# Expert units of the last graph: two pairs of PSUM banks for the up-projections, issued two units ahead

## The chip, the cores and the metric

The kernel runs on one core of one Trainium2 chip. The metric is the device time of one execution in microseconds (us). TensorE (PE) multiplies into PSUM, a memory of eight banks of 128 x 512 float32 values here; VectorE (DVE), ScalarE (ACT) and GpSimd (POOL) are the other compute engines, and SyncE (SP) issues most DMAs. Each engine works through its own queue in order, and semaphores hold one engine until another has done something.

## The reference

Eight graphs of 1024 nodes with 128 features. Layer norm, then three rounds of a gated graph network (a dense 1024 x 1024 adjacency matrix times the features, then a GRU cell), then a residual add, a second layer norm and a feed-forward layer of eight experts (128 to 256 to 128), of which each node takes the two that its gate scores highest:

```
x = x + gnn(layernorm(x), adj, ...)                      # 3 rounds: A^T (h W_l), GRU cell
xf = layernorm(x)
mask = one_hot(top_k(xf @ Wg + bg, 2)).sum()             # node x 8, two ones in a row
h = gelu(einsum('td,edh->teh', xf, W1) + b1)             # up-projection, 256 wide
y = einsum('teh,ehd->ted', h, W2) + b2                   # down-projection
x = x + einsum('ted,te->td', y, mask)
```

## The kernel before, in words

Graphs 0 to 6 are routed: the normalised rows are scattered to DRAM by expert, read back in tiles of 512 rows (`step`, 24 tiles in a first stretch for graphs 0 to 4 and 12 in a second for graphs 5 and 6; M = 36), multiplied by their expert's weights, stored, and gathered back by POOL with one indirect DMA for 128 rows (`gather`, 16 of them for a graph). DVE adds what came back to the residual (`total`, two halves of a graph, one add of the two experts' rows and one add to x).

Graph 7, the last, isn't routed. It is computed densely in 16 **units** (`UNITS`): for each of two halves of 512 nodes and each of eight experts one up-projection, one activation, one down-projection, one masked add. The units run at the very end of the program, on all queues behind the second stretch of tiles. Their code, by engine:

- PE, `unit_up(u)`: two chunks c of 128 hidden features, three matmuls of 512 columns each (the inputs are split into a high and a low part), into the bank `U[c]`. Before a chunk PE waits until the activation of the unit before has emptied that bank (`need(pe, d_gelu, HC * u + c - 1)`).
- ACT, `unit(u)`: for each chunk one Gelu of 128 x 512 from `U[c]` into `gd[u % 2][c]` (the tiles rt and zt in the profile), once the chunk is there.
- PE, `unit_down(u)`: waits for both Gelus of the unit, then writes four tiles of 128 x 128 into `Y[u % 2]`. In the instruction stream this is 16 matmuls.
- DVE, `unit(u)`: four masked adds of 128 x 128 from `Y` onto x. Behind units 0, 1, 8, 9, 13 and 14 stand the six half `total`s of graphs 4, 5 and 6 (`SUMS_AT`), each waiting for its gathers.

There are two `U` banks, one per chunk, so a unit's up-projection can't be in flight while the one before it is still being read. PE's order at the end is: up 0, the eight small matmuls that transpose the mask (`sel_rows`), down 0, the bias product (`bias_rows`), up 1, down 1, up 2, down 2, and so on:

```
for u in range(len(UNITS)):
    unit_down(u)
    ...
    if u + 1 < len(UNITS):
        unit_up(u + 1)
```

SP stores the finished graphs; its last two transfers are graph 6 (512 KB, after both its totals) and the second half of graph 7 (256 KB, after the last masked add). POOL's queue ends with the gathers of graphs 4, 5 and 6; the first of graph 5 waits until the last tile of the second stretch has been stored.

In the profile L1378 is a tile's down-projection, L1355 a tile's up-projection, L1413 a unit's up-projection, L1423 its down-projection, L1397 the mask transposes, L1404 the bias product, L778 the Gelu of a unit, L794 the copy of the mask, L1150 the masked adds, L982 and L984 the two adds of a `total`, L603 the gathers, L468 the store of a tile, L524 the store of half of graph 7.

Of the kernel before, what the change touches and what calls it, by code (L numbers as in the profile page):

```python
# [10 lines left out]
ACT = mybir.ActivationFunctionType  # L11
# [3 lines left out]
P = 128  # L15
# [5 lines left out]
CT = CH // P  # L21
# [3 lines left out]
HC = 2  # L25
# [103 lines left out]
def gnn_ffn(nc, x, adj, weight, w_ih, w_hh, b_ih, b_hh, Wg, bg, W1, b1, W2, b2, out):  # L129
    with ExitStack() as whole:  # L130
# [9 lines left out]
        def bank(i):  # L140
            return psum[:, i, :]
# [1 line left out]

        AG, (R, Z, HN, IN), TR = [bank(0), bank(1)], [bank(2), bank(3), bank(4), bank(5)], [bank(6), bank(7)]
        XT, U, TRF = [bank(0), bank(3)], [bank(1), bank(4)], bank(7)
        SELT, BIAS = [bank(0), bank(7)], [bank(3).rearrange("p (t d) -> p t d", t=CT), bank(6).rearrange("p (t d) -> p t d", t=CT)]
        Y = [bank(5).rearrange("p (t d) -> p t d", t=CT), bank(2).rearrange("p (t d) -> p t d", t=CT)]


# [492 lines left out]
        def _(act):  # L642
# [128 lines left out]
            def unit(u):  # L771
                k = u % 2
                c2, e = UNITS[u]
                need(act, d_down, u - 1)
                for c in range(HC):
                    act.wait_ge(d_up, HC * u + c + 1)
                    at = HC * e + c
                    nc.scalar.activation(gd[k][c], U[c], ACT.Gelu, bias=b1_all[:, at:at + 1]).then_inc(d_gelu, 1)  # L778

            input_apply(0)  # L780
            input_hi(0)
# [7 lines left out]
            graph(LAST)  # L789
            for n in body(1):  # L790
                step(1, n)
            for c2 in range(2):
                act.wait_ge(selT_full, c2 + 1)
                nc.scalar.activation(selT[:, c2, :], SELT[c2][0:E, :], ACT.Copy).then_inc(selT_made, 1)  # L794
            for u in range(len(UNITS)):
                unit(u)

        @block.vector
        def _(dve):
# [342 lines left out]
            def unit(u):  # L1142

                c2, e = UNITS[u]
                dve.wait_ge(d_down, u + 1)
                dve.wait_ge(bias_added, c2 + 1)
                need(dve, d_added, CT * u)
                for t in range(CT):
                    row = x2_tile(LAST, CT * c2 + t)
                    nc.vector.scalar_tensor_tensor(out=row, in0=Y[u % 2][:, t, :], scalar=sel[:, CT * c2 + t, e:e + 1], in1=row,  # L1150
                                                   op0=ALU.mult, op1=ALU.add).then_inc(d_added, 1)

            input_norm(0)
# [50 lines left out]
        def _(pe):  # L1204
# [37 lines left out]
            def aggregate(b, l, c, part):  # L1242
                for t in range(CT * part, CT * part + CT):
                    for h in (hidden(l, hN_hi), hidden(l, hN_lo)):
                        ins = nc.tensor.matmul(AG[c], h[:, t, :], A[b % 2 if b < LAST else 0][:, t, CH * c:CH * c + CH],  # L1245
                                               start=(t == 0 and h is hidden(l, hN_hi)), stop=(t == T - 1 and h is hidden(l, hN_lo)))
                if part == 1:
                    ins.then_inc(ag_full, 1)
# [35 lines left out]
            def graph(b):  # L1284
                routed = 1 <= b < LAST
                for l in range(LAYERS):
# [39 lines left out]
                        step(HEAD[b], STRETCH[HEAD[b]][0] - 2)  # L1326
                    from_ag(b, l, 1)

            def step(s, n):
                i = n - STRETCH[s][0]  # L1330
                late = LATE[s]
                m = n + 2
                if there(s, m):
                    k = m % 2
                    pe.wait_ge(xg_in[m % 4], 16 * PARTS * (m // 4 + 1))
                    need(pe, x_lo, m - 1)
                    if m == STRETCH[s][0] + 1:
                        pe.wait_ge(z_done, 6 * (LAST + s))
                    for t in range(CT):
                        ins = nc.tensor.transpose(XT[turned_at(s, m)][:, P * t:P * t + P], xg[m % 4][:, t, :], ident[:, :])  # L1340
                    ins.then_inc(xt_full, 1)
                m = n + 1
                if there(s, m):
                    p = m % 2
                    pe.wait_ge(w1_set, m + 1)
                    pe.wait_ge(x_lo, m + 1)
                    if m == STRETCH[s][0]:
                        pe.wait_ge(t_done, 6 * (LAST + s))
                    j = turned_at(s, m)
                    for c in range(HC):  # L1350
                        need(pe, g_made, 2 * m + c - 1)
                        for h in range(PARTS):
                            hi, lo = w1[p][:, h, P * c:P * c + P], w1[p][:, h, HC * P + P * c:HC * P + P * c + P]
                            for i3, (w, v) in enumerate(((hi, xT_hi), (hi, xT_lo), (lo, xT_hi))):
                                ins = nc.tensor.matmul(U[c][:, part(h, SUB)], w, v[j][:, part(h, SUB)], start=(i3 == 0), stop=(i3 == 2))  # L1355
                        ins.then_inc(u_full, 1)
                m = n
                if s == 0 and m == STRETCH[0][1] - 1:

                    pe.wait_ge(prep_lo, B)  # L1360
                    pe.wait_ge(a_made, 8 * LAST + CT)
                    pe.wait_ge(x_lo, STRETCH[0][1])
                    aggregate(LAST, 0, 0, 0)
                    pe.wait_ge(g_made, 2 * STRETCH[0][1] - 1)
                    aggregate(LAST, 0, 1, 0)
                if there(s, m):
                    k = m % 2
                    e = [nc.values_load(of(tab_e, PARTS * m + h), engines=[ENGINE.PE], min_val=0, max_val=E - 1) for h in range(PARTS)]
                    pe.wait_ge(g_made, 2 * m + 2)
                    need(pe, yo_made, m - 1)  # L1370
                    if m == STRETCH[s][0]:
                        pe.wait_ge(t2_done, 6 * (LAST + s))
                        pe.wait_ge(r_done, 6 * (LAST + s))
                        pe.wait_ge(w2_in, 16)
                    pe.sem_inc(passed_by["pe"], 1)
                    for t in range(CT):
                        for c in range(HC):
                            ins = nc.tensor.matmul(y_bank(s, m)[:, t, :], g[k][c][:, P * t:P * t + P],  # L1378
                                                   w2_all[:, bass.ds(e[t // ST], 1), c, :].rearrange("p o d -> p (o d)"),
                                                   start=(c == 0), stop=(c == HC - 1))  # L1380
                    ins.then_inc(down, 1)
                if s == 0 and i == AT[0]["places"]:
                    count(LAST - 2, TRF, True)
                for c in range(2):
                    if i == AT[s]["last"][c]:
                        output_turn("last", late, 2, c, TRF, True)
                    if i == AT[s]["result"][c]:
                        result_turn(late, c, TRF, True)
                if i == AT[s]["scores"]:
                    scores(late, TRF, True)  # L1390
                if s == 0 and i == AT[s]["count"]:
                    count(late, TRF, True)
# [11 lines left out]
                    ins = nc.tensor.matmul(BIAS[c2][:, t, :], selT[:, c2, P * t:P * t + P], b2_rows[:, :], start=True, stop=True)  # L1404
                ins.then_inc(bias_full, 1)

            def unit_up(u):
                c2, e = UNITS[u]
                for c in range(HC):
                    need(pe, d_gelu, HC * u + c - 1)  # L1410
                    hi, lo = w1_all[:, e, P * c:P * c + P], w1_all[:, e, HC * P + P * c:HC * P + P * c + P]
                    for j, (w, v) in enumerate(((hi, xd_hi), (hi, xd_lo), (lo, xd_hi))):
                        ins = nc.tensor.matmul(U[c], w, v[:, c2, :], start=(j == 0), stop=(j == 2))  # L1413
                    ins.then_inc(d_up, 1)

            def unit_down(u):
                k = u % 2
                c2, e = UNITS[u]
                pe.wait_ge(d_gelu, HC * u + HC)
                need(pe, d_added, CT * (u - 1))  # L1420
                for t in range(CT):
                    for c in range(HC):
                        ins = nc.tensor.matmul(Y[k][:, t, :], gd[k][c][:, P * t:P * t + P], w2_all[:, e, c, :], start=(c == 0), stop=(c == HC - 1))  # L1423
                ins.then_inc(d_down, 1)

            pe.wait_ge(id_made, 3)
# [20 lines left out]
            graph(LAST)  # L1447
            for n in body(1):
                step(1, n)
            pe.wait_ge(x_lo, M)  # L1450
            pe.wait_ge(late_lo, 2)
            pe.wait_ge(g_made, 2 * M)
            unit_up(0)
            pe.wait_ge(id_bf, 1)
            pe.wait_ge(gate, 7 * LAST + 7)
            for c2 in range(2):
                sel_rows(c2)
            pe.wait_ge(yo_made, M)
            pe.wait_ge(b2_rows_in, 16)
            for u in range(len(UNITS)):  # L1460
                unit_down(u)
                if u == 0:
                    for c2 in range(2):
                        bias_rows(c2)
                if u + 1 < len(UNITS):
                    unit_up(u + 1)


_INS = ['x', 'adj', 'L0_gnn_weight', 'L0_gnn_w_ih', 'L0_gnn_w_hh', 'L0_gnn_b_ih', 'L0_gnn_b_hh', 'L0_ffn_Wg',
# [19 lines left out]
```

## Time and profile before

| | |
|---|---|
| runs | 718.81 us median of 3 (711.28, 718.81, 720.14) |
| profiled execution | 714.26 us |
| its span | 712.5 us, so 1.76 us lie outside it |
| PE busy | 650.5 us (91%) |
| DVE, ACT, POOL busy | 510.5 (72%), 334.4 (47%), 338.9 us (48%) |
| mean granted TensorE clock | 0.98 |

A share of the span is a mean over stages that differ. The change touches only the last 80 us, so the views that matter are those of that stretch: busy time and granted clock by stretch, the instructions of each engine in order of time, and the chain of work that ended last. The granted clock is 1.00 at 2.4 GHz and 0.50 at 1.2 GHz. A matmul's duration in the timeline has a modelled end; the distance between the starts of two consecutive ones is its issue time.

### The profile page before, as it was taken

What the parts mean: (1) busy time and instruction counts of PE and PEld (TensorE: products, weight loads), DVE (VectorE), ACT (ScalarE), POOL (GpSimd) and SP (SyncE); (2) the same over time, 40 slices, a digit from 0 to 9 for tenths busy, and PEclk for the clock granted to TensorE, in tenths of its full rate; (3) what the DMA queues carried; (4) which work ended last, traced back from release to release, by engine and by line L of the source; (5) the groups of instructions that cost most, each with busy time, mean ns of one, the idle gap of its engine ahead of it and who ended that gap; (6) DMA issues with size and microseconds to landing.
All of it is one profiled execution on the core that took longest, in us unless ns stands there. A gap on an engine that the chain in (4) does not pass through costs nothing.

```text
span 712.5 us, 12321 instructions
## 1 busy us (share of the span) xinstructions
PE 650.5 (91%) x3689; PEld 549.3 (77%) x3689; DVE 510.5 (72%) x1199; ACT 334.4 (47%) x633; POOL 338.9 (48%) x336
## 2 busy tenths in 40 slices
PE   2899999999999999999999979898899988888786
PEld 1678788778778878878877769898887777877665
DVE  3567787997898898898788788767636767554233
ACT  2145437437437536635733765654433353732322
POOL 2112322256546636636637704601717757777720
PEclk9999999999999999999999999999999989998999
DMA  8411912212411511511342265753522256642221
GB/s 280 166 60 54 297 53 92 96 53 91 153 46 52 196 41 49 200 45 49 107 124 68 67 237 160 241 153 122 161 78 53 73 148 172 175 140 79 57 63 44
DMA packets 58622, 81.89 MB, mean 115 GB/s; under 512 B 9136, under 2 KB 44606, under 8 KB 58558
## 3 DMA queue, kind: packets, MB, share of 16 engines
q1 hardware_dynamic: 47952, 64.77, 28.0%
q0 software_dynamic: 7168, 14.69, 7.0%
q10 hardware_dynamic: 3438, 1.65, 0.9%
q8 instruction: 31, 0.51, 0.3%
q14 instruction: 33, 0.27, 0.1%
HBM read 57.76 MB, written 23.33 MB: 114 GB/s over the span
## 4 chain that ended last, share of the span: by engine, by line
PE 65%; DVE 13%; ACT 7%; POOL 4%; issue 4%; DMA 4%; DVEq 1%; ACTq 1%; SPq 0%; POOLq 0%
PE banks L1252 22%; PE banks L1245 17%; PE banks L1378 7%; PE banks L1423 5%; PE banks L1355 5%; PE banks L1209 3%; POOL got L603 3%; DMA x<-in_x_dram 2%; PE banks L1413 2%; PE banks L1228 2%; ACT rt L778 1%; ACT zt L778 1%; PE banks L1340 1%; DVEq L995 1%; ACT rt L714 1%
## 5 line engine op out<-in xcount | busy, mean ns | idle before, releaser
L584 POOL DMA_INDIRECT sorted_x<-xr,rows_now x112 | 114.5, 1023 | 90.0 <-DVEq L902 58.5
L1245 PE MATMUL banks<-A,hN_hi 128*128 128x512 f32 x384 | 153.6, 400 | 0.2
L1245 PE MATMUL banks<-A,hN_lo 128*128 128x512 f32 x384 | 150.3, 391 | 0.0
L603 POOL DMA_INDIRECT got<-sorted_y,slots x112 | 110.6, 987 | 53.3 <-issue 47.6
L571 POOL TENSOR_TENSOR zh<-zt,hT 128x512 f32<-128x512 f32 x42 | 55.1, 1312 | 168.7 <-ACT zt L716 168.6
L1245 PEld LDWEIGHTS banks<-A,hN_hi 128*128 128x128 f32 x384 | 72.3, 188 | 17.4 <-DVE hN_lo L963 2.8
L1245 PEld LDWEIGHTS banks<-A,hN_lo 128*128 128x128 f32 x384 | 72.4, 188 | 14.4
L702 ACT ACTIVATE ag_hi<-banks 128x512 fp32r<-128x512 f32 x48 | 28.6, 596 | 116.1 <-PE banks L1245 116.1
L1007 DVE TENSOR_TENSOR ag_lo<-banks,ag_hi 128x512 fp32r<-128x512 f32 x48 | 32.5, 688 | 43.8 <-ACT ag_hi L702 43.2
L1252 PE MATMUL banks<-hT_hi,wh_hi 128*128 128x512 f32 x144 | 60.0, 416 | 3.6 <-DVE hT_lo L828 2.4
L1252 PE MATMUL banks<-ag_hi,wi_hi 128*128 128x512 f32 x144 | 59.0, 410 | 2.6 <-DVE ag_lo L1007 2.6
L822 DVE TENSOR_SCALAR A<-stage 128x1024 fp32r<-128x1024 int32 x64 | 59.0, 952 | 0.0
L714 ACT ACTIVATE rt<-banks,brz 128x512 f32<-128x512 f32 x48 | 33.2, 691 | 54.6 <-PE banks L1252 53.8
L1252 PE MATMUL banks<-hT_hi,wh_lo 128*128 128x512 f32 x144 | 57.7, 400 | 0.0
L1252 PE MATMUL banks<-hT_lo,wh_hi 128*128 128x512 f32 x144 | 57.5, 399 | 0.0
L1252 PE MATMUL banks<-ag_hi,wi_lo 128*128 128x512 f32 x144 | 57.1, 397 | 0.0
L1252 PE MATMUL banks<-ag_lo,wi_hi 128*128 128x512 f32 x144 | 56.9, 395 | 0.0
L1083 DVE TENSOR_TENSOR yo<-banks,b_all 128x256 f32<-128x256 f32 x72 | 27.1, 418 | 33.3 <-PE banks L1378 22.7
L1150 DVE SCALAR_TENSOR_TENSOR x<-banks,sel,x 128x128 f32<-128x128 f32 x64 | 18.0, 344 | 40.9 <-PE banks L1423 40.9
L724 ACT ACTIVATE rt<-rt,bcol 128x512 f32<-128x512 f32 x48 | 34.9, 726 | 23.9 <-DVE rt L1021 23.8
L1355 PE MATMUL banks<-ag_hi,hN_lo 128*128 128x256 f32 x144 | 33.9, 317 | 8.4 <-DVE hN_lo L1096 8.4
L1039 DVE SCALAR_TENSOR_TENSOR rt<-zt,rt 128x512 f32<-128x512 f32 x48 | 33.1, 690 | 9.8 <-ACT rt L724 9.8
(191 smaller groups left out, 1440.0 us busy)
## 6 DMA issues: line engine op xcount, KB each, us to landing
stage<-in_adj_dram SPq DMA_DIRECT2D x64, 512.0 KB, 4.4
xg<-sorted_x SPq DMA_DIRECT2D x72, 128.0 KB
sorted_y<-yo SPq DMA_DIRECT2D x36, 256.0 KB
out_dram<-x SPq DMA_DIRECT2D x7, 512.0 KB
sorted_x<-zeros SPq DMA_DIRECT2D x18, 128.0 KB
sorted_x<-xr,rows_now POOLq DMA_INDIRECT x112
got<-sorted_y,slots POOLq DMA_INDIRECT x112
x<-in_x_dram ACTq DMA_DIRECT2D x2, 512.0 KB, 7.7
```

What stands on the lines that cost most here:

```text
L571: nc.gpsimd.tensor_tensor(zh[c][:, :], zt[c][:, :], hidden(l, hT)[:, c, :], ALU.mult).then_inc(zh_done, 1)
L584: nc.gpsimd.indirect_dma_start(out=sorted_x[round_of(b)], out_offset=bass.IndirectOffsetOnAxis(ap=rows_now[:, t, k:k + 1].bitcast(U32), ax ...
L603: nc.gpsimd.indirect_dma_start(out=got[:, q % 2, t, j, :], out_offset=None, in_=sorted_y[r], in_offset=bass.IndirectOffsetOnAxis(ap=y_rows ...
L714: nc.scalar.activation(rt[c][:, :], R, ACT.Sigmoid, bias=brz[:, 0:1]).then_inc(r_done, 1)
L724: nc.scalar.activation(rt[c][:, :], rt[c][:, :], ACT.Tanh, bias=bcol[:, 2:3]).then_inc(n_done, 1)
L822: nc.vector.tensor_scalar(A[b % 2 if b < LAST else 0][:, t, :], stage[:, t % STG, :], 0, None, ALU.not_equal).then_inc(a_made, 1)
L1039: nc.vector.scalar_tensor_tensor(out=rt[c][:, :], in0=zt[c][:, :], scalar=1.0, in1=rt[c][:, :], op0=ALU.subtract, op1=ALU.mult).then_inc(v ...
L1245: ins = nc.tensor.matmul(AG[c], h[:, t, :], A[b % 2 if b < LAST else 0][:, t, CH * c:CH * c + CH], start=(t == 0 and h is hidden(l, hN_hi) ...
L1252: ins = nc.tensor.matmul(dst, w, r, start=(start and i == 0), stop=(stop and i == 2))
L1355: ins = nc.tensor.matmul(U[c][:, part(h, SUB)], w, v[j][:, part(h, SUB)], start=(i3 == 0), stop=(i3 == 2))
L1378: ins = nc.tensor.matmul(y_bank(s, m)[:, t, :], g[k][c][:, P * t:P * t + P], w2_all[:, bass.ds(e[t // ST], 1), c, :].rearrange("p o d -> p ...
L1423: ins = nc.tensor.matmul(Y[k][:, t, :], gd[k][c][:, P * t:P * t + P], w2_all[:, e, c, :], start=(c == 0), stop=(c == HC - 1))
```

## The change

The up-projections get two pairs of banks, `UD[0]` = banks 3 and 6 for even units and `UD[1]` = `U` = banks 1 and 4 for odd ones. The bias product moves from banks 3 and 6 to 0 and 7, which are those of the mask transposes. The two `Y` banks change places between odd and even units. PE's order becomes: up 0 ahead of the last tile's down-projection, up 1 behind it, the mask transposes, down 0, the bias product, up 2, down 1, up 3, down 2, and so on, with down 14 and down 15 next to each other at the end. ACT's Gelus of unit 0 move ahead of the two mask copies. The wait for the last tile's output to have left its bank (`yo_made`, M) moves from ahead of down 0 to ahead of down 1. No instruction is added or taken away.

```diff
-        SELT, BIAS = [bank(0), bank(7)], [bank(3).rearrange("p (t d) -> p t d", t=CT), bank(6).rearrange("p (t d) -> p t d", t=CT)]
+        SELT, BIAS = [bank(0), bank(7)], [bank(i).rearrange("p (t d) -> p t d", t=CT) for i in (0, 7)]
+
+        UD = [[bank(3), bank(6)], U]
...
-                    nc.scalar.activation(gd[k][c], U[c], ACT.Gelu, bias=b1_all[:, at:at + 1]).then_inc(d_gelu, 1)
+                    nc.scalar.activation(gd[k][c], UD[k][c], ACT.Gelu, bias=b1_all[:, at:at + 1]).then_inc(d_gelu, 1)
...
+            unit(0)
             for c2 in range(2):
                 act.wait_ge(selT_full, c2 + 1)
                 nc.scalar.activation(selT[:, c2, :], SELT[c2][0:E, :], ACT.Copy).then_inc(selT_made, 1)
-            for u in range(len(UNITS)):
+            for u in range(1, len(UNITS)):
                 unit(u)
...
+            def unit_up(u):
+                k = u % 2
+                c2, e = UNITS[u]
+                for c in range(HC):
+                    need(pe, d_gelu, HC * (u - 2) + c + 1)
+                    hi, lo = w1_all[:, e, P * c:P * c + P], w1_all[:, e, HC * P + P * c:HC * P + P * c + P]
+                    for j, (w, v) in enumerate(((hi, xd_hi), (hi, xd_lo), (lo, xd_hi))):
+                        ins = nc.tensor.matmul(UD[k][c], w, v[:, c2, :], start=(j == 0), stop=(j == 2))
+                    ins.then_inc(d_up, 1)
...
+                if s == 1 and m == M - 1:
+
+                    pe.wait_ge(x_lo, M)
+                    pe.wait_ge(late_lo, 2)
+                    unit_up(0)
                 if there(s, m):
...
-            pe.wait_ge(x_lo, M)
-            pe.wait_ge(late_lo, 2)
             pe.wait_ge(g_made, 2 * M)
-            unit_up(0)
+            unit_up(1)
             pe.wait_ge(id_bf, 1)
             pe.wait_ge(gate, 7 * LAST + 7)
             for c2 in range(2):
                 sel_rows(c2)
-            pe.wait_ge(yo_made, M)
             pe.wait_ge(b2_rows_in, 16)
             for u in range(len(UNITS)):
+                if u == 1:
+                    pe.wait_ge(yo_made, M)
                 unit_down(u)
                 if u == 0:
                     for c2 in range(2):
                         bias_rows(c2)
-                if u + 1 < len(UNITS):
-                    unit_up(u + 1)
+                if u + 2 < len(UNITS):
+                    unit_up(u + 2)
```

PE before, at the last tile of the second stretch (L1378 is a tile's down-projection, L1368 loads the tile's expert numbers; rt and zt are the activations read):

```order
L1378 MATMUL banks<-w_all,rt_73 128x128
L1368 TENSOR_LOAD tab_e
L1368 ISA x2
L1368 TENSOR_LOAD tab_e
L1368 ISA x2
L1378 ISA [waits g_made,yo_made]
L1378 MATMUL banks<-w_all,zt_74 128x128
```

PE of the change, at the same place (L1396 is the tile's down-projection, L1386 the loads, L1339 a unit's up-projection):

```order
L1396 MATMUL banks<-w_all,rt_73 128x128
L1339 MATMUL banks<-hT_hi_60,A_57 128x512 [waits late_lo,x_lo]
L1339 MATMUL banks<-hT_lo_62,A_57 128x512
L1339 MATMUL banks<-hT_hi_60,A_57 128x512 x2
L1339 MATMUL banks<-hT_lo_62,A_57 128x512
L1339 MATMUL banks<-hT_hi_60,A_57 128x512
L1386 TENSOR_LOAD tab_e
L1386 ISA x2
L1386 TENSOR_LOAD tab_e
L1386 ISA x2
L1396 ISA [waits g_made,yo_made]
L1396 MATMUL banks<-w_all,zt_74 128x128
```

The six matmuls of up 0 now stand between the two last tiles' down-projections.

ACT before, behind the last Gelu of the tiles (L769 copies the identity, L794 the mask, L778 is the Gelu of a unit, rt those of unit 0, zt those of unit 1):

```order
L769 ACTIVATE ident_bf<-ident 128x128 [waits h_done]
L794 ACTIVATE selT<-banks 8x512 [waits selT_full] x2
L778 ACTIVATE rt_72<-banks,b_all 128x512 [waits d_up]
L778 ACTIVATE rt_73<-banks,b_all 128x512 [waits d_up]
L778 ACTIVATE zt_74<-banks,b_all 128x512 [waits d_up]
```

ACT of the change (L771, L797 and L780 are the same three):

```order
L771 ACTIVATE ident_bf<-ident 128x128 [waits h_done]
L780 ACTIVATE rt_72<-banks,b_all 128x512 [waits d_up]
L780 ACTIVATE rt_73<-banks,b_all 128x512 [waits d_up]
L797 ACTIVATE selT<-banks 8x512 [waits selT_full] x2
L780 ACTIVATE zt_74<-banks,b_all 128x512 [waits d_up]
```

The Gelus of unit 0 no longer stand behind the mask copies, which wait for PE's mask transposes.

## Rows read from the trace of the kernel before

**Rows 1.** Stretches: busy PE, PEld, DVE, ACT, POOL; PEclk, DMA share, GB/s.

```profile
610.00:634.00 24.00, 23.18 (x193) 22.28 (x194) 18.35 (x41) 12.74 (x30) 18.51 (x19) 1.00 0.56 160
642.00:651.00 9.00, 8.02 (x30) 6.20 (x29) 5.24 (x14) 2.18 (x4) 6.87 (x8) 0.62 0.19 51
651.00:708.60 57.60, 46.84 (x302) 38.71 (x302) 20.14 (x62) 17.70 (x27) 23.94 (x25) 1.00 0.21 58
```

**Rows 2.** Waits, 630 to 713 us: total, times, longest.

```profile
PE banks L1423 <- ACT rt L778: 7.6, 8, 2.2
PE banks L1423 <- ACT zt L778: 6.2, 8, 0.8
```

**Rows 3.** Timeline of PE, one unit: start, us, line, shape, idle before.

```profile
651.57 2.05 PE L1423 MATMUL banks<-w_all,rt 128*128 128x128 f32 x16 [0.78 <-ACT rt L778]
653.38 0.48 PE L1413 MATMUL banks<-hT_hi,A 128*128 128x512 f32 x1
...
654.62 0.39 PE L1413 MATMUL banks<-hT_hi,A 128*128 128x512 f32 x1
655.79 2.05 PE L1423 MATMUL banks<-w_all,zt 128*128 128x128 f32 x16 [0.78 <-ACT zt L778]
```

**Rows 4.** Chain of waits through the same unit: start, us, what.

```profile
654.42 1.33 ACT zt L778 x2
```

**Rows 5.** Timeline of PE from the last tiles into the units.

```profile
629.83 0.28 PE L1355 MATMUL banks<-ag_hi,hN_lo 128*128 128x256 f32 x1
629.95 1.95 PE L1378 MATMUL banks<-w_all,rt 128*128 x16
632.08 2.05 PE L1378 MATMUL banks<-w_all,zt 128*128 x16 [0.18 <-issue]
...
635.44 0.61 PE L1397 MATMUL banks<-ident_bf,sel_bf 128*8 128x128 bf16 x8
638.22 2.02 PE L1423 MATMUL banks<-w_all,rt 128*128 128x128 f32 x16 [2.16 <-ACT rt L778]
640.17 2.05 PE L1404 MATMUL banks<-b_rows,selT 8*128 8x128 f32 x16
642.14 0.50 PE L1413 MATMUL banks<-hT_hi,A 128*128 128x512 f32 x1
...
645.03 3.78 PE L1423 MATMUL banks<-w_all,zt 128*128 128x128 f32 x16 [0.78 <-ACT zt L778]
648.47 0.77 PE L1413 MATMUL banks<-hT_hi,A 128*128 128x512 f32 x1
```

**Rows 6.** Timeline of DVE in the units.

```profile
642.86 1.12 DVE L1150 SCALAR_TENSOR_TENSOR x<-banks,sel,x 128x128 f32<-128x128 f32 x4
643.89 0.68 DVE L982 TENSOR_TENSOR got<-got 128x512 f32<-128x512 f32 x1
644.61 0.69 DVE L984 TENSOR_TENSOR x<-x,got 128x512 f32<-128x512 f32 x1
...
708.56 1.12 DVE L1150 SCALAR_TENSOR_TENSOR x<-banks,sel,x 128x128 f32<-128x128 f32 x4 [1.78 <-PE banks L1423]
```

**Rows 7.** Timeline of POOL: first gather of graph 5, last of graph 6.

```profile
642.00 0.95 POOL L603 DMA_INDIRECT got<-sorted_y,slots x1 [0.30 <-issue]
...
681.23 1.03 POOL L603 DMA_INDIRECT got<-sorted_y,slots x1 [0.30 <-issue]
```

**Rows 8.** Half-microsecond stretches: the last two columns are DMA share and GB/s.

```profile
683.00:683.50 0.50, 0.50 (x5) 0.42 (x4) 0.28 (x2) 0.00 (x0) 0.00 (x0) 1.00 0.42 98
...
708.50:709.00 0.50, 0.02 (x1) 0.00 (x0) 0.44 (x2) 0.00 (x0) 0.00 (x0) 1.00 0.94 287
```

**Rows 9.** Timeline of SP's queue: last tile stores, last store of all.

```profile
632.83 2.59 SPq L468 DMA_DIRECT2D sorted_y<-yo  x2
...
709.71 0.37 SPq L524 DMA_DIRECT2D out_dram<-x  x1
```

**Rows 10.** Timeline of PE, an earlier gap.

```profile
610.32 0.39 PE L1355 MATMUL banks<-ag_hi,hN_lo 128*128 128x256 f32 x1 [2.23 <-DVE hN_lo L1096]
```

More of the change, by code:

```diff
@@ L1149, in unit @@
                     row = x2_tile(LAST, CT * c2 + t)
-                    nc.vector.scalar_tensor_tensor(out=row, in0=Y[u % 2][:, t, :], scalar=sel[:, CT * c2 + t, e:e + 1], in1=row,
+                    nc.vector.scalar_tensor_tensor(out=row, in0=Y[(u + 1) % 2][:, t, :], scalar=sel[:, CT * c2 + t, e:e + 1], in1=row,
                                                    op0=ALU.mult, op1=ALU.add).then_inc(d_added, 1)
@@ L1405, in bias_rows @@
                 ins.then_inc(bias_full, 1)
[L1407 to L1414, printed above, removed]
             def unit_down(u):
@@ L1422, in unit_down @@
                     for c in range(HC):
-                        ins = nc.tensor.matmul(Y[k][:, t, :], gd[k][c][:, P * t:P * t + P], w2_all[:, e, c, :], start=(c == 0), stop=(c == HC - 1))
+                        ins = nc.tensor.matmul(Y[(u + 1) % 2][:, t, :], gd[k][c][:, P * t:P * t + P], w2_all[:, e, c, :],
+                                               start=(c == 0), stop=(c == HC - 1))
                 ins.then_inc(d_down, 1)
```

## Prediction

> **What bounds the kernel now.** I read the busy time by stretch first. From 651 to 708.6 us PE is busy for 46.84 of 57.6 us at a granted clock of 1.00, DVE for 20.14, ACT for 17.70 [rows 1]. No engine is full there, whereas in the tiles before it PE is busy for 23.18 of 24 us [rows 1]. So the end of the program is bound by a wait, not by work. The list of waits names it: in front of the down-projections (L1423) PE stands idle 16 times, 13.8 us in all (7.6 and 6.2), each time released by a Gelu [rows 2]. The timeline of PE shows one unit: 0.78 us idle, a down-projection, an up-projection, 0.78 us idle again, with 4.22 us from one start to the next (651.57 to 655.79) [rows 3]. The chain of waits shows what fills the hole: two Gelus, 1.33 us [rows 4]. PE issues up u, can do nothing until both chunks have been through ACT, and only then begins down u. The reader should see that DVE's adds (1.12 us a unit) [rows 6] are too short to matter, and that ACT and PE take turns.
>
> **The change, part by part.** All in issue time, the distance between starts. A down-projection takes 653.38 - 651.57 = 1.81 us. An up-projection is six matmuls; 653.38 to 654.62 are five steps, 1.24 us, so six are 1.49 [rows 3]. A unit of PE work is 3.30 us, and 4.22 - 3.30 = 0.92 is lost in each.
>
> *The loop.* With two pairs of banks, up u+1 stands between up u and down u on PE, and a whole down besides: PE spends 1.49 + 1.81 us or more after up u before it reaches down u. The Gelus need 1.33 us from the second on, the first starts under the up itself [rows 4]. ACT's load is 1.33 of 3.30 us a unit, so it never falls behind. The bank that up u+2 writes was emptied by the Gelus of unit u, which down u has waited for already: no new wait. `Y` stays double-buffered; down u needs the adds of unit u-2, which are done 1.1 us after down u-2, while PE has 4.8 us of other work (two ups, one down) in between; with a `total` behind them (0.68 + 0.69 and a short step, 1.41) [rows 6] that still holds. 15 units (1 to 15) give 15 x 0.92 = **13.8 us**.
>
> *The start.* Before, up 0 stands behind the last tile, and its Gelus behind the mask copies, so PE waits 2.16 us in front of down 0 [rows 5]. In issue time the hole is 638.22 - (635.44 + 0.37) = 2.41 us; 0.37 is my estimate for the mask transposes, their 0.61 less the 0.24 by which a down's duration (2.05) exceeds its issue time. Now the Gelus of unit 0 run under the last tile's down, and ACT gets to the mask copies before PE has done up 1 and down 0. **2.4 us** go. The last tile's down starts 632.08 - (629.95 + 1.81) = 0.32 us later than PE could (loads of expert numbers) [rows 5]; up 0 now stands there and covers the **0.3**.
>
> What up 0 ahead of that down delays: the last tile, by about 1.2 us, hence its store and the gathers of graph 5. SP has issued the tile stores by 635.42 [rows 9]; a later one by 1.2 has 2.8 us (the last store of all to the span's end, 709.71 to 712.5 [rows 9]) to land by 639.4, and POOL comes to graph 5 at 642.00, held by nothing before that [rows 7]. Covered with 2.6 us to spare; without that cover POOL would start late and I would lose what exceeds it. The wait moved from down 0 to down 1 costs nothing, that tile being out of its bank before PE is through down 0 and the bias product. The bias banks are free once the masks are copied, which the bias product waits for anyway.
>
> *The clock.* From 642 to 651 the granted clock is 0.62 [rows 1], both levels mixed. From down 0 to down 2 PE takes 13.35 us (638.22 to 651.57), where bias and two units are 642.14 - 640.17 + 2 x 4.22 = 10.41 [rows 3, 5]: 2.9 us lost. PE had been idle for 2.16 us some four us earlier [rows 5]. That hole closes, so I count the **2.9** as won, though a hole of 2.23 us before 610.32 [rows 10] was followed by a full clock until 634 [rows 1]; this is the term I trust least, and its bounds are 0 and 2.9.
>
> *Sum for PE.* From 631.76: 16 ups x 1.49 + 17 downs x 1.81 (one is the tile's) + 0.37 + 1.97 bias = 56.95, so PE ends its issue at 688.71 and the last adds could begin 0.24 later, at 688.95. They began at 708.56 [rows 6]. That is 19.6 us, and the four terms above give 19.4.
>
> *What is late next.* Between units 14 and 15 no up stands any more, but DVE has unit 14's adds and half of graph 6's `total` there: down 14 ends at 687.14, adds to 688.2, `total` to 689.6. So the last adds start 0.7 later and end at 690.7 instead of 709.68: 19.0. Then SP's last two transfers: graph 6 (512 KB) is released at 689.6, 1.1 us ahead of the last 256 KB, not 2.9 as before; at the 287 GB/s that such a store reaches [rows 8] it needs 1.8 us, so the last one queues 0.5 to 0.7 us. Left: **18.4 us**.
>
> The unknown price is a down right behind an up with no wait. Nearest is a tile's down behind its up, 0.12 us after the last of the shorter matmuls, no gap [rows 5]: 0. The other end is a hole of half the old one, 0.4 a unit, 6 us; I take 0, the same kind of hand-over.
>
> On its own time the profiled execution goes from 714.26 to 695.9; from the median of 718.81 it would be 700.4. The four times shown average 716, so I forecast **698 us**. About 2% (14.4 us, limit 704.4) is what a measurement of this kernel can tell from no change.
>
> **The rivals.**
> 1. *The low clock stays* (or moves to another unit). For it: the gap before 610 had no such effect. Price 2.9: 15.5 won, 698.8 on the own time, 703.3 on the median. Near the limit, mostly faster. 0.15.
> 2. *The gathers become the bound.* POOL issues the last 32 one every 1.27 us (642.00 to 681.23, 31 steps) without a wait, to 682.26, and the last bytes move until 683.5 [rows 7, 8]. DVE would ask for graph 6 after unit 13, at 685.0: 1.4 us of slack. From landing on, two half `total`s and two units of adds remain, 5.1 us, so the end can't be before 688.6: no gain over 20 us. If the gathers slip by 5 us, 3.6 are lost: 14.8 won, 704 on the median. Against it: nothing on POOL is moved. 0.12.
> 3. *The clock falls under the units* (the side that is slower). The denser loop cycles four up banks instead of two. At the low level a down took 645.03 to 648.47, 3.44 us [rows 5], 1.9 times 1.81; a unit would be 6.27 instead of 3.30, 3.0 more. Seven low units eat the gain, eleven make the kernel slower by 2% (33 - 18.4 = 14.6, 733 us). Against: 57.6 us with a hole in every unit ran at 1.00 [rows 1], and the change takes the holes away. 0.05. The Trainium skill, "TensorE: Matmul & The Clock Gate", section "A second HAM failure mode: psum-queue depth-cycling", tells of a kernel that cycled through PSUM banks each iteration, idled briefly between groups of matmuls and had its clock swing between the two levels. By that rule the units would swing, and this rival would be the forecast; the trace of before, with such idling in every unit at a full clock, disagrees.
> 4. *It doesn't do what it says*: another wait holds PE in every unit (a bank, the adds), and half of the 13.8 stays: 11.5 won, 707. No row shows such a wait. 0.06.
>
> My forecast has 0.62.
>
> **From cases to numbers.** Faster by over 2%: nearly all of the forecast (0.60), two thirds of rival 1 (0.10), a quarter of rival 2 (0.03): 0.73. Slower by over 2%: 0.04. Within: 0.23. Range: 18.4 to 20 off the lowest run (711.28) gives 691 to 693, 15.5 off the highest 704.6, and rivals 2 and 4 reach 704 to 709. I take 690 to 708.
>
> **What would show it.** Right: starts of consecutive downs 3.3 us apart; no idle time in front of them on a Gelu; granted clock 1.00 from 630 to the end; the last adds at about 689.6, released by DVE's own `total`; the last gather still at 681; the two last stores touching. Wrong: idle time in front of the ups or downs, released by DVE or ACT; DVE idle in front of L982; a clock below 0.9 in any ten us of the units. The forecast fails if the clock falls for more than a unit or two, or if PE shows a hand-over price that the tiles didn't.

## The result and the profile after

The change takes 694.83 us (median of 4 runs, 692.59 to 696.55) beside 716.1 us of the kernel before (4 runs, 711.28 to 720.14): a ratio of 0.970, 95% interval 0.963 to 0.978. In a later session it was 694.99 beside 717.03 (0.970, 0.967 to 0.973). The forecast was 698 with a range of 690 to 708.

The profiled execution takes 696.55 us, its span is 694.8. The busy time and clock by stretch (columns as in [rows 1]: PE, PEld, DVE, ACT, POOL, PEclk, DMA share, GB/s), from the last tiles to the end of the units:

```profile
633.00:689.00 56.00, 56.00 (x401) 51.37 (x400) 28.74 (x84) 22.54 (x37) 38.75 (x41) 1.00 0.34 96
640.00:651.00 11.00, 11.00 (x79) 10.00 (x78) 7.32 (x18) 4.37 (x8) 8.56 (x9) 1.00 0.29 78
```

PE is busy in all of 56 us, where it was for 46.84 of 57.6 [rows 1], and the clock is whole where it was 0.62. The list of waits from 630 us on has no row for PE any more; [rows 2] had 16 waits with 13.8 us. PE's timeline from the last tiles on, which answers to [rows 5], and one unit, which answers to [rows 3]:

```profile
632.22 1.95 PE L1396 MATMUL banks<-w_all,rt 128*128 x16
633.93 0.47 PE L1339 MATMUL banks<-hT_hi,A 128*128 128x512 f32 x1
...
635.39 1.95 PE L1396 MATMUL banks<-w_all,zt 128*128 x16
...
638.66 0.61 PE L1415 MATMUL banks<-ident_bf,sel_bf 128*8 128x128 bf16 x8
639.20 2.05 PE L1432 MATMUL banks<-w_all,rt 128*128 128x128 f32 x16
641.19 2.05 PE L1422 MATMUL banks<-b_rows,selT 8*128 8x128 f32 x16
...
644.66 1.95 PE L1432 MATMUL banks<-w_all,zt 128*128 128x128 f32 x16
646.36 0.48 PE L1339 MATMUL banks<-hT_hi,A 128*128 128x512 f32 x1
...
647.82 1.95 PE L1432 MATMUL banks<-w_all,rt 128*128 128x128 f32 x16
...
687.52 1.95 PE L1432 MATMUL banks<-w_all,zt 128*128 128x128 f32 x16
```

There is no bracket with idle time in it. From one down-projection to the next are 3.16 us (644.66 to 647.82) instead of 4.22. A down that follows an up without a wait takes 1.70 us (644.66 to 646.36) and its row reads 1.95; with a wait it took 1.81 and read 2.05. The end, on DVE and then on SP's queue, answers to [rows 6] and [rows 9]:

```profile
684.56 1.13 DVE L1153 SCALAR_TENSOR_TENSOR x<-banks,sel,x 128x128 f32<-128x128 f32 x4 [2.03 <-PE banks L1432]
685.60 0.68 DVE L985 TENSOR_TENSOR got<-got 128x512 f32<-128x512 f32 x1
...
687.72 1.13 DVE L1153 SCALAR_TENSOR_TENSOR x<-banks,sel,x 128x128 f32<-128x128 f32 x4 [0.71 <-PE banks L1432]
688.76 0.68 DVE L985 TENSOR_TENSOR got<-got 128x512 f32<-128x512 f32 x1
689.48 0.69 DVE L987 TENSOR_TENSOR x<-x,got 128x512 f32<-128x512 f32 x1
690.09 1.12 DVE L1153 SCALAR_TENSOR_TENSOR x<-banks,sel,x 128x128 f32<-128x128 f32 x4
```

```profile
674.40 16.17 SPq L475 DMA_DIRECT2D out_dram<-x  x2
691.24 0.37 SPq L526 DMA_DIRECT2D out_dram<-x  x1
```

The last adds stand right behind DVE's own `total`, with no wait for PE, and from the last store to the end of the span are 3.6 us instead of 2.8.

Whole spans differ also by what happens before the units: in this profile the last but one tile's down-projection starts 2.3 us later than in [rows 5] (632.22 against 629.95; in the second profiles that come below it is 630.36 against 631.77, so the change doesn't cause it). To compare kernels I take the **tail**, from that start to the end of the last adds. Before it is 709.68 - 629.95 = 79.7 us, in the change 691.21 - 632.22 = 59.0: 20.7 us. With 2.3 lost ahead of it and 0.8 behind it, that is the 17.7 us between the two spans.

### The profile page after: what moved, and what is told of

Same layout as the page of the kernel before. It is cut to its first block, busy times and chain, and to the rows that moved or that the text cites. A ratio compares the mean times of both kernels' runs of the same rounds, so it can differ in the third digit from the quotient of the medians.

```text
span 694.8 us, 12322 instructions
## 1 busy us (share of the span) xinstructions
PE 642.5 (92%) x3689; PEld 547.2 (79%) x3689; DVE 512.3 (74%) x1199; ACT 334.0 (48%) x633; POOL 338.3 (49%) x336
## 4 chain that ended last, share of the span: by engine, by line
PE 69%; DVE 15%; issue 4%; ACT 4%; POOL 2%; DVEq 2%; DMA 2%; ACTq 1%; SPq 0%; POOLq 0%
PE banks L1255 23%; PE banks L1248 20%; PE banks L1396 7%; PE banks L1368 5%; PE banks L1432 4%; PE banks L1212 4%; PE banks L1339 3%; PE banks L1231 2%; DVEq L998 1%; PE banks L1353 1%; ACT rt L716 1%; DVE rt L1042 1%; DMA rt<-in_L_ffn_bg_dram 1%; POOL sorted_x L586 1%; DVE hT L1046 1%
## 5 line engine op out<-in xcount | busy, mean ns | idle before, releaser
L825 DVE TENSOR_SCALAR A<-stage 128x1024 fp32r<-128x1024 int32 x64 | 61.0, 984 | 0.0
L1368 PE MATMUL banks<-ag_hi,hN_lo 128*128 128x256 f32 x144 | 31.2, 299 | 10.0 <-DVE hN_lo L1099 10.0
L1396 PE MATMUL banks<-w_all,rt 128*128 x288 | 38.4, 290 | 2.2 <-ACT zt L756 2.2
```

The lines of the kernel that those rows point to most:

```text
L825: nc.vector.tensor_scalar(A[b % 2 if b < LAST else 0][:, t, :], stage[:, t % STG, :], 0, None, ALU.not_equal).then_inc(a_made, 1)
```

## The experiments

Theory: what pays is the issue order, since it puts a down and an up of other units between a unit's up and its down. Rivals: the second pair of banks pays; the Gelus are still on the path; the low clock is a thing of its own.

Each ratio is to runs of the kernel before in the same session.

| kernel | median us | ratio to before, 95% | tail us |
|---|---|---|---|
| before, two profiles | 716.1 to 717.0 | | 79.7, 82.9 |
| the change, two profiles | 694.8, 695.0 | 0.970 (0.967 to 0.973) | 59.0, 59.4 |
| order alone, one pair of banks | 696.8 | 0.972 (0.969 to 0.975) | 61.2 |
| two pairs, one unit ahead | 709.3 | 0.989 (0.987 to 0.992) | 74.4 |
| Gelus of unit 0 late | 699.4 | 0.976 (0.973 to 0.979) | 62.8 |
| Gelus twice | 696.2 | 0.972 (0.970 to 0.974) | 59.0 |
| total of graph 6 early | 693.0 | 0.968 (0.965 to 0.971) | 58.6 |

**Order alone, one pair of banks.**

```diff
-        UD = [[bank(3), bank(6)], U]
+        UD = [U, U]
-                    need(pe, d_gelu, HC * (u - 2) + c + 1)
+                    need(pe, d_gelu, HC * (u - 1) + c + 1)
                     pe.wait_ge(late_lo, 2)
+                    pe.wait_ge(g_made, 2 * M)
                     unit_up(0)
```

> The issue order of the change with one pair of up banks (1 and 4) for all units; up u waits until the Gelus of unit u-1 have emptied them. Theory (the order hides the Gelus, the second pair isn't needed: the Gelus of unit u+1 end about 0.65 us after up u+1 and down u, 1.70 us, stands before up u+2): starts of downs 3.16 us apart, no idle time in front of ups or downs, time within 1 us of the change, about 695. Rival (the second pair is what frees PE): PE waits in front of the ups, 0.6 to 0.9 us a unit, starts of downs about 4 us apart, 705 to 710.

PE in the units, and the stretches with the clock:

```profile
648.13 1.95 PE L1433 MATMUL banks<-w_all,rt 128*128 128x128 f32 x16
...
651.29 1.95 PE L1433 MATMUL banks<-w_all,zt 128*128 128x128 f32 x16
```

```profile
642.50:646.50 4.00, 4.00 (x19) 3.71 (x18) 2.48 (x7) 1.37 (x2) 2.95 (x4) 0.57 0.18 49
646.50:689.00 42.50, 42.50 (x301) 39.28 (x300) 20.77 (x64) 17.01 (x26) 26.87 (x28) 1.00 0.28 77
```

```profile
634.00 2.05 PE L1397 MATMUL banks<-w_all,zt 128*128 x16 [0.38 <-issue]
```

Downs are 3.16 us apart and PE is busy throughout the units; the one idle stretch of PE from 630 us on is the last row, in front of the last tile's down. So nothing waits for a bank in the loop: that is the theory, and the rival that the banks pay is out. The time isn't within 1 us of the change, as I expected, but 2 us longer (696.8 beside 694.8 and 695.0), and the tail is 2.2 us longer, for two reasons outside the loop. The last tile's down starts 0.55 us after up 0 is through (633.45 to 634.00): with one pair, up 0 writes banks that the tiles use, so a wait had to be put ahead of it, and that wait also holds back the loads of expert numbers behind it, which I take for the cause but didn't test. And the clock fell for some 3.4 us (0.57 of 4 us, half of which is lost, 1.7).

**Two pairs of banks, one unit ahead.**

```diff
             pe.wait_ge(g_made, 2 * M)
-            unit_up(1)
...
-                if u + 2 < len(UNITS):
-                    unit_up(u + 2)
+                if u + 1 < len(UNITS):
+                    unit_up(u + 1)
```

> Two pairs of banks and up 0 ahead of the last tile's down, as in the change, but each further up one unit ahead (up u+1 behind down u, as before). Theory (the order is what pays): 0.78 us idle in front of downs 1 to 15, starts of downs 4.2 us apart, 15 to 16 us slower than the change, about 711; the hole in front of down 0 is closed, and if the fall of the clock at 642 came from that hole, the granted clock stays at 1.00 in the units. Rival (the banks pay): starts of downs 3.2 us apart, 695. Rival on the clock: it falls all the same, and the run is 3 us slower than 711.

```profile
652.58 2.05 PE L1432 MATMUL banks<-w_all,zt 128*128 128x128 f32 x16 [0.78 <-ACT zt L780]
...
656.80 2.05 PE L1432 MATMUL banks<-w_all,rt 128*128 128x128 f32 x16 [0.78 <-ACT rt L780]
```

The old hole is back, 4.22 us from down to down, with both pairs in place. Against the change the loop costs 74.4 - 59.0 = 15.4 us in the tail, as expected; the medians lie 14.3 to 14.5 apart. What is left of the gain, 79.7 - 74.4 = 5.3 us, is the start of the units and the clock, which stayed at 1.00 there and in the units behind, with the hole in each of them:

```profile
640.00:651.00 11.00, 9.35 (x64) 7.91 (x63) 6.72 (x17) 2.70 (x4) 8.56 (x9) 1.00 0.31 87
651.00:705.00 54.00, 43.89 (x283) 36.08 (x282) 19.24 (x59) 17.18 (x26) 25.61 (x27) 1.00 0.19 54
```

**The Gelus of unit 0 behind the mask copies again.**

```diff
-            unit(0)
             for c2 in range(2):
                 act.wait_ge(selT_full, c2 + 1)
...
-            for u in range(1, len(UNITS)):
+            for u in range(len(UNITS)):
                 unit(u)
```

> The change with ACT's Gelus of unit 0 put back behind the mask copies, nothing else. Theory (the clock falls after the hole): PE idles about 2.3 us in front of down 0, the granted clock falls some 4 us later for 7 to 8 us, and the run is 4 to 5 us slower than the change, 699 to 700. Rival (the fall has nothing to do with that hole): clock 1.00 through the units, 1 to 2.3 us slower, 696 to 697. By either the starts of downs are 3.16 us apart afterwards.

```profile
640.38 3.42 PE L1431 MATMUL banks<-w_all,rt 128*128 128x128 f32 x16 [2.16 <-ACT rt L780]
```

```profile
640.50:644.50 4.00, 4.00 (x21) 3.77 (x22) 0.00 (x0) 0.87 (x2) 2.85 (x4) 0.57 0.21 53
644.50:692.00 47.50, 47.50 (x338) 43.92 (x336) 25.05 (x73) 18.32 (x28) 29.87 (x31) 1.00 0.26 73
```

The hole of 2.16 us is back and the clock falls at once behind it. The tail is 3.8 us longer: 2.2 of hole and about 1.7 of clock. But it falls at once and not some 4 us later, and it stays down for half as long as I had expected, 3.4 us in a loop without holes.

**Every Gelu twice** (the first one of each pair writes to scratch and isn't used).

```diff
+        again = mem.over("again", [P, 2 * E * HC, CH], BF16, "A0")
...
+                    nc.scalar.activation(again[:, HC * u + c, :], UD[k][c], ACT.Gelu, bias=b1_all[:, at:at + 1])
                     nc.scalar.activation(gd[k][c], UD[k][c], ACT.Gelu, bias=b1_all[:, at:at + 1]).then_inc(d_gelu, 1)
```

> The change with every Gelu of the units issued twice (the first into a scratch tile), so ACT works 2.6 us a unit instead of 1.3. Theory (in the change ACT has 3.16 us a unit and PE doesn't wait for it): starts of downs 3.16 us apart, time within 1 us of the change, 694 to 696. Rival (the Gelus are still on the path, only shorter than before): 0.5 to 1.3 us more a unit, 703 to 715.

```profile
665.43 0.69 ACT L781 ACTIVATE again<-banks,b_all 128x512 bf16<-128x512 f32 x1 [0.74 <-PE banks L1341]
666.01 0.68 ACT L782 ACTIVATE zt<-banks,b_all 128x512 f32<-128x512 f32 x1
666.58 0.69 ACT L781 ACTIVATE again<-banks,b_all 128x512 bf16<-128x512 f32 x1
667.15 0.70 ACT L782 ACTIVATE zt<-banks,b_all 128x512 f32<-128x512 f32 x1
668.59 0.69 ACT L781 ACTIVATE again<-banks,b_all 128x512 bf16<-128x512 f32 x1 [0.74 <-PE banks L1341]
```

```profile
633.00:688.00 55.00, 54.89 (x389) 50.08 (x388) 27.46 (x81) 39.70 (x66) 38.15 (x40) 1.00 0.33 93
```

```profile
684.81 1.95 PE L1434 MATMUL banks<-w_all,rt 128*128 128x128 f32 x16
686.86 2.05 PE L1434 MATMUL banks<-w_all,zt 128*128 128x128 f32 x16
```

ACT works for 39.70 of 55 us instead of 22.54 of 56, and still idles 0.74 us in each unit; the tail is 59.0 us as in the change (the median, 696.2, is 0.2 above what I expected). In the loop the Gelus are off the path, with 0.74 us of 3.16 to spare. Only down 15, which has no up ahead of it, starts 0.3 us later (2.05 us behind down 14 instead of 1.78), and the last adds wait for DVE's `total` then anyway.

**The change and the kernel before, once more.**

> The change itself once more, beside the kernel with the earlier total. From the start of the last but one tile's down-projection to the end of the last adds 59.0 us, as in its first profile. If a fall of the clock in the units needs the 2.2 us hole in front of down 0, the granted clock is 1.00 from 630 to the end of the units again; if it can come without, it may fall here, for about 3.5 us, at a price near 1.8 us.

> The kernel before once more, for a second profile. If the fall of the clock in its units follows the 2.2 us hole in front of down 0, it is there again, within about 5 us of the hole; if it is a matter of chance, it may be missing, and the stretch from the last but one tile's down-projection to the last adds is then 76.8 us instead of 79.7.

The change: clock 1.00 again, but DVE now waits once, for the gathers of graph 6:

```profile
632.00:687.50 55.50, 55.50 (x395) 50.81 (x394) 27.74 (x82) 21.89 (x34) 39.15 (x41) 1.00 0.33 94
```

```profile
682.70 1.12 DVE L1153 SCALAR_TENSOR_TENSOR x<-banks,sel,x 128x128 f32<-128x128 f32 x4 [2.03 <-PE banks L1432]
684.90 0.69 DVE L985 TENSOR_TENSOR got<-got 128x512 f32<-128x512 f32 x1 [1.08 <-DMA got<-sorted_y,slots]
```

The kernel before: the hole and the fall are there again, and the fall lasts for 14 us:

```profile
640.08 2.43 PE L1423 MATMUL banks<-w_all,rt 128*128 128x128 f32 x16 [2.16 <-ACT rt L778]
642.45 3.78 PE L1404 MATMUL banks<-b_rows,selT 8*128 8x128 f32 x16
```

```profile
641.50:655.50 14.00, 13.22 (x50) 11.14 (x48) 5.49 (x14) 1.86 (x3) 10.65 (x12) 0.51 0.19 53
655.50:713.50 58.00, 47.12 (x304) 38.72 (x302) 20.46 (x61) 18.08 (x28) 21.72 (x23) 1.00 0.19 54
```

The tail is 82.9 us, 3.2 more than in the first profile; without any fall it would be 76.8, so this one costs 6.1 us.

**Both halves of graph 6's total behind unit 13**, a version that might beat both kernels.

```diff
-                        if SUMS_AT[q] == (kind, at - h):
+                        if SUMS_AT[q] == (kind, at - (0 if q == LAST - 1 else h)):
```

> The change with both halves of graph 6's total behind unit 13 (before: one behind 13, one behind 14). Theory (DVE's total between the adds of units 14 and 15 and the store queueing behind graph 6's are what is left behind PE): the last adds start 0.4 to 0.6 us earlier, graph 6's store is released 1.5 us earlier, so the span ends 1.2 to 1.6 us earlier against the last tile, 0.2% of the time. Rival (the gathers of graph 6 land too late for that place): DVE waits in front of the first total, and the gain is under 0.5 us or negative.

```profile
684.95 0.68 DVE L985 TENSOR_TENSOR got<-got 128x512 f32<-128x512 f32 x1
685.66 0.69 DVE L987 TENSOR_TENSOR x<-x,got 128x512 f32<-128x512 f32 x1
686.27 0.68 DVE L985 TENSOR_TENSOR got<-got 128x512 f32<-128x512 f32 x1
686.99 0.69 DVE L987 TENSOR_TENSOR x<-x,got 128x512 f32<-128x512 f32 x1
687.60 2.39 DVE L1153 SCALAR_TENSOR_TENSOR x<-banks,sel,x 128x128 f32<-128x128 f32 x8
```

DVE didn't wait for the gathers here. The tail is 58.6 us, and from the end of the adds to the end of the span are 2.8 us again (692.8 - 689.99) instead of 3.6: 1.2 us together, the low end of what was expected (against the change's second profile, taken in the same session, 1.5). The medians lie 2.0 us apart (692.95 and 694.99), the intervals of the two ratios overlap, so by time alone it can't be told from the change.

## Why the prediction was right, point by point

- **What bounds the units**: right. Two Gelus between a unit's up and its down, and nothing else; two of the experiments show it from both sides (old order with new banks, new order with doubled Gelus), and the new order with the old pair of banks shows that the order is what removes the wait.
- **The loop**, 13.8 forecast: 15.4 measured in the tail. The mechanism was right and the term too small. I took a down as 1.81 us, which is the issue time of one that has waited. Without a wait it is 1.70. The sign stood in my own [rows 5]: the tile's down right behind its up reads 1.95, the one behind a hole 2.05. I read that row for the gap in front of it (none) and not for its length. An up is 1.46, not 1.49. So a unit is 3.16, not 3.30, and 1.06 us are won in each of 15, which is 15.9 on PE; 0.5 of it is lost again at the last adds (below).
- **The start**, 2.4 and 0.3: the list of waits has neither hole any more. Putting ACT's order back alone brings 2.16 us of idle time back. The mask transposes take 0.54, not my 0.37, so the first hole was 2.2 in issue time and not 2.4.
- **The clock**, 2.9, the term I trusted least: in both profiles of the change there is no fall, in both of the kernel before there is one. It cost 2.9 in the first and 6.1 in the second, so the term was right for the profile that I read and too small for the other. The first rival (the low clock stays) didn't happen in these two profiles. That closing the hole in front of down 0 is what kept the clock up is likely (with ACT's order put back the fall is back) but not certain, as the end of this section says.
- **DVE's total late next**, 0.65: 690.09 against 687.52 + 1.70 + 0.28, when PE's last down would have released it, is 0.6. The kernel with the earlier total takes that away.
- **The last stores queue**, 0.5 to 0.7: 0.8, and the same kernel takes it back to 2.8 us from the last adds to the end.
- **The gathers** (second rival): half right. I gave them 1.4 us of slack. In one profile DVE didn't wait, in the other it did, for 1.08 us. The term that was too small ate that slack: DVE asked for graph 6 at 683.82 there, 53.5 us into the tail, where my sum had 55.05 (685.0 - 629.95), and the last gather stood 0.7 us later in the tail than before (682.38 - 630.36 against 681.23 - 629.95). They don't set the gain, but the chain of gathers ends about where PE's does, so there is no more to win from PE alone at this place.
- **The clock under a denser loop** (third rival): no. In 56 us at 100% busy over four up banks the clock is 1.00. The case that I weighed there, of the Trainium skill's "TensorE: Matmul & The Clock Gate" (section "A second HAM failure mode: psum-queue depth-cycling"), has short idles between groups of matmuls besides the cycling through banks. The change has no such idles and is no test of it; two pairs of banks, one unit ahead, has both, four up banks and 0.78 us idle in each unit, and ran at 1.00 from 651 to 705, so that trace doesn't agree.
- **It doesn't do what it says** (fourth rival): no. But the change does more than the loop needs: there the second pair of banks gives nothing that the order doesn't give with one pair. What it does spare is the wait ahead of up 0, behind which 0.55 us were lost.
- **The whole**: 18.4 forecast; 20.7 in the tail less 0.8 behind it, 19.9. The 1.5 us too few are the loop's: from the tail's start to down 15 PE won 21.2 us instead of 19.4, and 1.3 instead of 1.0 were lost behind that. Ahead of the tail the profile of the change lost 2.3 us, in tiles that are the same in both kernels. That this execution took 696.55 us, beside the 695.9 that I had for it, is therefore partly luck, since the two nearly cancel. The medians lie further apart, 21.3 and 22.0 us, and the forecast of 698 was 3 us too high: the tails of the second profiles differ by 23.5 us (82.9 - 59.4), most of the surplus being the longer fall of the clock before.

What stays open is why the clock falls. In the units it fell within 5 us of the hole of 2.16 us in all three profiles that have it, and in one of the six that don't: with one pair of banks, where the last hole was 0.6 us, some nine us earlier. In the tiles farther up the two profiles of the change, first and second, differ at the same place:

```profile
602.00 0.39 PE L1368 MATMUL banks<-ag_hi,hN_lo 128*128 128x256 f32 x1 [2.42 <-DVE hN_lo L1099]
```

```profile
599.64 0.58 PE L1368 MATMUL banks<-ag_hi,hN_lo 128*128 128x256 f32 x1 [2.30 <-DVE hN_lo L1099]
```

Behind the first the clock stayed at 1.00 (600 to 608 us), behind the second it was 0.65 from 600 to 604. So a hole of this length may be followed by a fall or not, and what decides isn't shown.

## What to carry to other kernels

Where one engine waits for another in every round of a loop, look first at whether the order of issue alone can put other rounds' work into the hole, before buffers are added: here one pair of banks would have done for the loop, because the reader empties them during the matmuls that the new order puts there. Take the price of a step from an instance that stands as it will stand afterwards (behind other work, or behind a wait), since the two differ. And when a bound of 20 us goes, work out what ends next to the microsecond: here DVE's last sum, the queued stores and the gathers all stood within 2 us of PE.

## What the runs showed of the hardware

- A down-projection of 16 matmuls issues in 1.70 us behind other matmuls and in 1.81 behind a wait, 0.1 us more. Which instruction takes the 0.1 us wasn't separated.
- How long the clock stayed low differed between the loops. With a hole of 0.78 us in every unit it stayed down for about 7 us in one profile and 14 us in another; in the loop without holes for 3.4 us, twice. That the holes lengthen it isn't shown by four falls: in the tiles of the change it was down for about 6.8 us (0.50 from 580 to 584 us, 0.65 from 584 to 588) with one hole of 0.80 us. If they do, closing them saves twice, the idle time and the time at half the clock.
